# The last pair of batches keeps its rows and multiplies by two block-diagonal tables

## The diff under test

The last pair alone gets another stage 3. ScalarE copies all 128 rows of a column half of G to `end_g` high in one instruction, VectorE subtracts to `end_g` low on the same rows. ScalarE picks the two batches' 64x64 tables into the diagonal blocks of two 128x128 tables, high and low, whose other blocks GpSimd set to zero at the start. Four matmuls for a column half (G high by table high and low, then G low by both) accumulate in one of the two PSUM banks that were unused, and VectorE adds x + bias from `res` in one 128x512 instruction, of which the result is stored. The copies to `low`, the two-part sums and GpSimd's addition fall away for this pair; the picking stands on ScalarE behind the copies to `low` of the pair before. The other pairs are as before. Left out of the diff: the semaphores' declarations.

```diff
--- before.py
+++ after.py
@@ -124,6 +124,11 @@
         g_ps = [pb(f"g_ps{h}", [P, NH], fp32) for h in range(HALVES)]
         o_ps = [pb(f"o_ps{b}", [P, O], fp32) for b in range(BP)]
 
+        end_w = [sb(f"end_w_{n}", [P, P], fp32r) for n in ("hi", "lo")]
+        end_g = [sb(f"end_g_{n}", [P, O], fp32r) for n in ("hi", "lo")]
+        end_ps = [pb(f"end_ps{h}", [P, NH], fp32) for h in range(HALVES)]
         s_cond = sem("cond_loaded")
         s_table = sem("table_loaded")
         s_scale = sem("scale_loaded")
...
@@ -218,10 +226,10 @@
                     at_least(sp, s_out[t], DMA * (r + (s + 1) // SLOTS))
                     load_x(pair + 1, t)
                 if isinstance(pair, int) and pair - 2 == LAST:
-                    sp.wait_ge(s_res, PAIRS)
-                    sp.dma_start(out_pairs[LAST, :, cols(0)], res[LAST % SLOTS][:, cols(0)]).then_inc(s_last_out, DMA)
-                    sp.wait_ge(s_last_res, BP)
-                    sp.dma_start(out_pairs[LAST, :, cols(1)], res[LAST % SLOTS][:, cols(1)]).then_inc(s_last_out, DMA)
+                    for h in range(HALVES):
+                        sp.wait_ge(s_end_res, h + 1)
+                        sp.dma_start(out_pairs[LAST, :, cols(h)], res[LAST % SLOTS][:, cols(h)]
+                                     ).then_inc(s_last_out, DMA)
                 elif exists(pair - 2):
                     t = (s - 2) % SLOTS
                     sp.wait_ge(s_res, pair - 1)
@@ -240,6 +248,8 @@
                 nc.gpsimd.tensor_tensor(xt_lo[two][:, :, :], xt[two][:, :, :], xt_hi[two][:, :, :].bitcast(fp32),
                                         ALU.subtract).then_inc(s_xtlo, 1)
 
+            for n in range(2):
+                nc.gpsimd.memset(end_w[n][:, :].bitcast(fp32), 0.0).then_inc(s_end_zero, 1)
             pool.wait_ge(s_scale, DMA)
             for k in POOL_SCALES:
                 pool.wait_ge(s_wq16, k + 1)
@@ -253,13 +263,11 @@
                                         ALU.subtract).then_inc(s_xtlo if n else s_first["xt_lo"], 1)
 
             def period(pair, s, r):
-                if exists(pair - 2):
+                if exists(pair - 2) and not (isinstance(pair, int) and pair - 2 == LAST):
                     t = (s - 2) % SLOTS
                     pool.wait_ge(s_xb, pair - 1)
                     pool.wait_ge(s_both, BP * (pair - 1))
-
-                    c = cols(0) if isinstance(pair, int) and pair - 2 == LAST else slice(0, O)
-                    nc.gpsimd.tensor_tensor(res[t][:, c], res[t][:, c], both[s % TWO][:, c], ALU.add
+                    nc.gpsimd.tensor_tensor(res[t][:, :], res[t][:, :], both[s % TWO][:, :], ALU.add
                                             ).then_inc(s_res, 1)
                 if exists(pair + 1):
                     at_least(pool, s_g, HALVES * pair)
@@ -292,6 +300,19 @@
                 for b in range(BP):
                     nc.scalar.activation(gg[two][b][rows(b), cols(h)], g_ps[h][rows(b), :], ACT.Copy
                                          ).then_inc(s_ghi, 1)
+            def end_high(h):
+                act.wait_ge(s_g, HALVES * LAST + h + 1)
+                nc.scalar.activation(end_g[0][:, cols(h)], g_ps[h][:, :], ACT.Copy).then_inc(s_end_hi, 1)
+            def end_pick():
+                act.wait_ge(s_end_zero, 2)
+                for b in range(BP):
+                    c = act.value_load(cond_sb[0:1, LAST * BP + b:LAST * BP + b + 1], min_val=0, max_val=S - 1)
+                    for n in range(2):
+                        nc.scalar.activation(end_w[n][rows(b), rows(b)],
+                                             parts[rows(b), bass.ds(c, 1), n * D:(n + 1) * D].bitcast(fp32)
+                                             .rearrange("p a d -> p (a d)"), ACT.Copy).then_inc(s_end_w, 1)
 
             act.wait_ge(s_idle, 1)
             nc.scalar.activation(table_load[:, :], idle[:, 0:1], ACT.Copy)
@@ -310,12 +331,17 @@
                     nc.scalar.activation(w[:, k - ACT_LAG, :], w16[:, k - ACT_LAG, :], ACT.Copy).then_inc(s_w_act, 1)
 
             def period(pair, s, r):
+                if isinstance(pair, int) and pair - 1 == LAST:
+                    end_high(1)
+                    return
                 if exists(pair - 1):
                     g_high(pair - 1, (s - 1) % TWO, 1)
                 if exists(pair + 1):
                     at_least(act, s_g, HALVES * pair)
                     take_high(pair + 1, (s + 1) % TWO)
-                if exists(pair):
+                if isinstance(pair, int) and pair == LAST:
+                    end_high(0)
+                elif exists(pair):
                     at_least(act, s_o, BP * (pair - 1))
                     if isinstance(pair, int) and pair == 0:
                         act.wait_ge(s_table, BP * DMA)
@@ -328,18 +354,14 @@
                         act.wait_ge(s_tlo, 1)
                         act.wait_ge(s_cond, DMA)
                     pick(pair, s % TWO)
-                if isinstance(pair, int) and pair - 1 == LAST:
-                    for b in range(BP):
-                        act.wait_ge(s_last_o, b + 1)
-                        act.wait_ge(s_both, BP * LAST)
-                        nc.scalar.activation(low[rows(b), cols(0)], o_ps[b][rows(1 - b), cols(0)], ACT.Copy
-                                             ).then_inc(s_low, 1)
-                elif exists(pair - 1):
+                if exists(pair - 1):
                     for b in range(BP):
                         act.wait_ge(s_o, BP * (pair - 1) + b + 1)
                         at_least(act, s_both, BP * (pair - 2) + b + 1)
                         nc.scalar.activation(low[rows(b), :], o_ps[b][rows(1 - b), :], ACT.Copy
                                              ).then_inc(s_low, 1)
+                if isinstance(pair, int) and pair == LAST:
+                    end_pick()
 
             rounds(act, period, 1)
 
@@ -359,6 +381,18 @@
                                             gg[two][b][rows(b), cols(h)].bitcast(fp32), ALU.subtract
                                             ).then_inc(s_glo, 1)
 
+            def end_low(h):
+                dve.wait_ge(s_end_hi, h + 1)
+                nc.vector.tensor_tensor(end_g[1][:, cols(h)], g_ps[h][:, :], end_g[0][:, cols(h)].bitcast(fp32),
+                                        ALU.subtract).then_inc(s_end_lo, 1)
+            def end_sum(h):
+                end = res[LAST % SLOTS]
+                dve.wait_ge(s_xb, PAIRS)
+                dve.wait_ge(s_end_o, h + 1)
+                nc.vector.tensor_tensor(end[:, cols(h)], end_ps[h][:, :], end[:, cols(h)], ALU.add
+                                        ).then_inc(s_end_res, 1)
 
             dve.wait_ge(s_scale, DMA)
             for k in range(KT):
@@ -383,6 +417,11 @@
                     ).then_inc(s_xt if h else s_first["xt"], 1)
 
             def period(pair, s, r):
+                if isinstance(pair, int) and pair - 1 == LAST:
+                    end_low(1)
+                    for h in range(HALVES):
+                        end_sum(h)
+                    return
                 if exists(pair - 1):
                     g_low(pair - 1, (s - 1) % TWO, 1)
                 if isinstance(pair, int) and pair == 0:
@@ -392,29 +431,14 @@
                 if exists(pair + 2) and not (isinstance(pair, int) and pair == 0):
                     dve.wait_ge(s_xtlo, pair + 1)
                     transpose(pair + 2, (s + 2) % SLOTS, r + (s + 2) // SLOTS, s % TWO)
-                if exists(pair):
+                if isinstance(pair, int) and pair == LAST:
+                    end_low(0)
+                elif exists(pair):
                     g_low(pair, s % TWO, 0)
                 if isinstance(pair, int) and pair == 0:
                     dve.wait_ge(s_xtlo, 1)
                     transpose(2, 2, 0, 0)
-                if isinstance(pair, int) and pair - 1 == LAST:
-                    at_least(dve, s_res, pair - 2)
-                    for b in range(BP):
-                        dve.wait_ge(s_last_o, b + 1)
-                        dve.wait_ge(s_low, BP * LAST + b + 1)
-                        nc.vector.tensor_tensor(both[LAST % TWO][rows(b), cols(0)], o_ps[b][rows(b), cols(0)],
-                                                low[rows(b), cols(0)], ALU.add).then_inc(s_both, 1)
-                    dve.wait_ge(s_xb, PAIRS)
-                    end = res[LAST % SLOTS]
-                    for b in range(BP):
-                        dve.wait_ge(s_last_o, BP + b + 1)
-                        nc.vector.tensor_tensor(end[rows(b), cols(1)], o_ps[b][rows(b), cols(1)],
-                                                end[rows(b), cols(1)], ALU.add).then_inc(s_last_sum, 1)
-                    for b in range(BP):
-                        dve.wait_ge(s_last_sum, b + 1)
-                        nc.vector.tensor_tensor(end[rows(b), cols(1)], o_ps[b][rows(1 - b), cols(1)],
```

(25 more changed lines are left out.)

## What the kernel has to compute

```python
# x (128, 64, 1024) f32, cond (128,) in 0..15, weights (16, 64, 64) f32
# w_q (1024, 1024) int8, scale and bias (1024,) f16
W = weights[cond]                                   # one 64x64 table per batch
y = einsum('bct,bcd->bdt', x, W)
w = w_q.astype(float16) * scale[None, :]
out = x + einsum('bsi,io->bso', y, w) + bias
```

## The kernel as it stood

| | |
|---|---|
| time, median of 3 runs | 582.67 us (581.24 to 582.79) |
| span of the profiled execution, first to last instruction | 579.6 us (no separate time of this execution was recorded) |
| mean granted TensorE clock | 0.974 |
| TensorE matmul busy | 551.0 us, 95% of the span |
| VectorE, ScalarE, GpSimd busy | 429.9, 391.9, 444.0 us |
| chain that ended last | TensorE 91%, of it stage 2 81% and stage 3 10% |
| one matmul of 128x512, stage 3 | 393 ns, overlapping with its neighbours |
| one ScalarE copy of G, 64x512 | 594 ns |
| one VectorE subtraction of G, 64x512 | 689 ns |

### One profiled run, no edit

One profiled execution on the slowest core, in us unless ns is written; L12 is line 12 of the kernel. 1 busy time (PEld: TensorE's weight loads), 2 busy tenths in 40 slices (PEclk: granted clock), 3 DMA queues, 4 the chain that ended last, 5 costly groups with the idle time before them and its releaser, 6 DMA issues.

```text
span 579.6 us, 9490 instructions
## 1 busy us (share of the span) xinstructions
PE 551.0 (95%) x2320; PEld 438.6 (76%) x2320; DVE 429.9 (74%) x468; ACT 391.9 (68%) x592; POOL 444.0 (77%) x198
## 2 busy tenths in 40 slices
PE   4569999999999999999999999999999999999994
PEld 1347788888888888888888888888888888888883
DVE  1587777777777777777787777778777877777766
ACT  3546677767676776777676767767776767677664
POOL 1145977888788878878888887888787788778774
PEclk8669999999999999999999999999999999999997
DMA  2524655555565556556655665566556655665522
GB/s 86 152 93 144 203 168 184 201 187 170 198 203 176 182 196 202 172 181 203 201 167 187 205 202 163 191 204 203 166 188 203 203 169 186 203 201 169 196 86 109
DMA packets 53882, 102.86 MB, mean 177 GB/s; under 512 B 3185, under 2 KB 36978, under 8 KB 53874
## 3 DMA queue, kind: packets, MB, share of 16 engines
q1 hardware_dynamic: 53874, 102.77, 54.1%
HBM read 69.21 MB, written 33.55 MB: 177 GB/s over the span
## 4 chain that ended last, share of the span: by engine, by line
PE 91%; SPq 3%; DVE 2%; DMA 2%; issue 1%; ACT 0%; DVEq 0%; ACTq 0%
PE g_ps L431 81%; PE o_ps L458 10%; DMA xq<-in_x_dram 2%; SPq L185 2%; SPq L193 1%; DVE w L374 1%; DVE both L422 0%; DVE res L411 0%; DVE xt L352 0%; DVE gg L358 0%; DVE w L367 0%; DVE both L405 0%; ACT low L341 0%; ACT gg L293 0%; DVEq L91 0%
## 5 line engine op out<-in xcount | busy, mean ns | idle before, releaser
L431 PE MATMUL g_ps<-w,xt_hi 128*128 128x512 f32 x1024 | 408.5, 399 | 19.9 <-POOL xt_lo L252 10.4
L431 PE MATMUL g_ps<-w,xt_lo 128*128 128x512 f32 x1024 | 408.6, 399 | 0.0
L293 ACT ACTIVATE gg<-g_ps 64x512 fp32r<-64x512 f32 x256 | 152.0, 594 | 153.5 <-PE g_ps L431 150.4
L431 PEld LDWEIGHTS g_ps<-w,xt_hi 128*128 128x128 f32 x1024 | 194.1, 190 | 68.7 <-issue 12.7
L431 PEld LDWEIGHTS g_ps<-w,xt_lo 128*128 128x128 f32 x1024 | 194.8, 190 | 47.0
L358 DVE TENSOR_TENSOR gg<-g_ps,gg 64x512 fp32r<-64x512 f32 x256 | 176.4, 689 | 70.0 <-ACT gg L293 63.6
L422 DVE TENSOR_TENSOR both<-o_ps,low 64x1024 f32<-64x1024 f32 x126 | 154.0, 1222 | 53.2 <-ACT low L341 51.3
L262 POOL TENSOR_TENSOR res<-res,both 128x1024 f32<-128x1024 f32 x64 | 153.5, 2398 | 44.0 <-DVE both L422 43.1
L271 POOL TENSOR_TENSOR res<-res,bias_bc 128x1024 f32<-128x1024 f32 x64 | 138.3, 2162 | 55.0 <-DMA res<-in_x_dram 54.9
L240 POOL TENSOR_TENSOR xt_lo<-xt,xt_hi 128x1024 fp32r<-128x1024 f32 x63 | 152.3, 2418 | 18.0 <-ACT xt_hi L280 18.0
L341 ACT ACTIVATE low<-o_ps 64x1024 f32<-64x1024 f32 x126 | 127.6, 1013 | 1.6
(11 more groups left out here) (18 smaller groups left out, 19.6 us busy)
## 6 DMA issues: line engine op xcount, KB each, us to landing
xq<-in_x_dram SPq DMA_DIRECT2D x256, 128.0 KB
res<-in_x_dram SPq DMA_DIRECT2D x64, 512.0 KB, 6.9
out_dram<-res SPq DMA_DIRECT2D x63, 512.0 KB, 7.6
wq_words<-in_L_ffn_w_q_dram SPq DMA_DIRECT2D x8, 128.0 KB
table<-in_L_cond_weights_dram SPq DMA_DIRECT2D x2, 256.0 KB, 6.3
out_dram<-res SPq DMA_DIRECT2D x2, 256.0 KB, 2.0
scale_bc<-in_L_ffn_scale_dram SPq DMA_DIRECT2D x1, 256.0 KB, 3.3
bias_bc<-in_L_ffn_bias_dram SPq DMA_DIRECT2D x1, 256.0 KB, 8.1
```

The costliest lines, as they stand in the source:

```text
L293: nc.scalar.activation(gg[two][b][rows(b), cols(h)], g_ps[h][rows(b), :], ACT.Copy).then_inc(s_ghi, 1)
L431: last = nc.tensor.matmul(g_ps[h][:, :], part[two][:, k, :], w[:, k, cols(h)], start=(k == 0 and part is xt_hi), stop=(k == KT - 1 and par ...
```

## Expected

TensorE was taken to bound the kernel until about 570.4 us, then the tail, with VectorE always working. Compute gives back 3.9 us, but colliding stores leave a gain of about 2.6 us: 580.1 us, range 578.6 to 581.8.

## Measured

Run time stayed within half a per cent, down by 0.3%.

With the change the kernel took 579.96 us (median of 15 runs, 577.78 to 581.01), the kernel before 581.32 us beside it (15 runs, 580.19 to 582.79): ratio 0.997, 95% interval 0.9958 to 0.9981. The profiled execution of the change took 580.11 us with a span of 578.3 us.

A forecast was written before the change was run, and what follows sets the result against it.

The forecast's parts named there:

- Up to the last product TensorE sets the pace and the change leaves that stretch alone: Stretch until about 570.4 us: TensorE sets the pace, unchanged; the change acts only on the tail, about 6.7 us at stake.
- The split sums fall away, and compute gives back 3.9 us: Tail after the last product of G: the second sum ends at 573.2 us, where the same point was 577.1 before.
- The forecast chain: Tail's new chain: one copy of G to 571.05 us, one subtraction to 571.8, first sum to 572.5, second to 573.2.
- ScalarE's copies start earlier, VectorE is free before G is done, and the four table copies fit: Before G ends: copies to low start at 566.7 us, VectorE's sum ends at 570.2, table copies fit from 568.7 to 570.4.
- The forecast's own start, 1.0 us earlier: ScalarE's copies to low for the pair before: start 1.0 us earlier, at 566.7; VectorE's sum then ends at 570.2, not 571.33.
- The stores then collide, and 1.3 of the 3.9 us are lost: Last stores: 512 KB and twice 256 KB leave together after GpSimd's addition at 572.7 us; all lands at 576.5, against 579.1.
- The sum, 2.6 us: Whole tail: net gain of about 2.6 us, stores landing at 576.5 against 579.1 us, giving 580.1 us for the kernel.
- The longer program slows the steady loop: Steady loop: new buffers or longer program cost 0.07 us in each of 64 pairs, 4.5 us, giving 584.6; slower had chance 0.05.

## Looking back

### Why the prediction came out as it did

The main cause of the gain is the shorter chain behind the last product of G, 2.95 us to VectorE's last sum in place of 6.7. The main reason that the gain stayed at about 0.3% (579.96 us against 581.32) is a 16 KB fetch of instructions for TensorE in the middle of the last stores, which both profiles of the change have. It keeps one of 16 DMA engines for 1.5 to 1.8 us, and the kernel ends with the last packet of that engine: the tail, from the last product to the last store packet, took 7.6 and 7.9 us with it, and 5.8 us in the three profiles of the same work without it there.

- *Up to the last product TensorE sets the pace and the change leaves that stretch alone: right.* From 60 us to there TensorE is busy without a gap in both profiles.
- *The split sums fall away, and compute gives back 3.9 us: right.* From the last product to VectorE's last sum it was 6.7 us before and is 2.95 us with the change, 3.8 us less. The forecast chain was 2.8 us; VectorE waits 0.30 us for the last matmuls, which the forecast had beside its first sum.
- *ScalarE's copies start earlier, VectorE is free before G is done, and the four table copies fit: right.* VectorE's sum of the pair before ends 0.4 us ahead of the last product; before, it ended 0.9 us behind it. The picks were done 1.1 us ahead. (The forecast's own start, 1.0 us earlier, gives 570.3 us for that sum and not its 570.2, still ahead of G at 570.4.)
- *The stores then collide, and 1.3 of the 3.9 us are lost: right in size.* GpSimd's addition for the pair before ends 2.2 us behind the last product (2.3 forecast), and 1 MB leaves in one go. Without that pair's 512 KB store, and with no fetch among the stores, the tail is 4.63 us in place of 5.83, 1.2 us shorter.
- *The sum, 2.6 us: too high for the change as it is, since the fetch of instructions among the last stores was no term of it.* In the two profiles of the change the tail shrank from 8.4 us to 7.6 and 7.9. With a wait that TensorE does not need left out, which makes its program 10 instructions shorter, no fetch falls there and the tail is 5.83 us, 2.55 less than before, which is the forecast sum; that kernel took 578.62 us, ratio 0.9951. With 80 more idle instructions on TensorE the fetch comes at 565.6 us, before the last stores: tail 5.84 us, 579.09 us, ratio 0.9945. Beside it, on the same chip, the change as it is took 581.75 us, ratio 0.9992. The same wait left out of the kernel before gave 1.0005.
- *"The longer program slows the steady loop", the forecast's way to a slower kernel: not seen.* From 60 to 560 us TensorE is busy without a gap and makes 2,148 matmuls before and 2,147 after. What cost time lay not in the loop but at the very end. The change makes TensorE's program 4 instructions longer (962 against 958), and both its profiles have a fourth packet of 16 KB, taken when TensorE was at its last instructions; neither the profile of the kernel before nor that of its form without the wait has one. TensorE's last matmul had ended and one instruction of the kernel was left when it came. Whether the four instructions decide it is not shown: there are two profiles on either side, and the place of the packets moves by more than four instructions between profiles.

That the forecast of 580.1 us lay so near the first measurement, 579.96, is luck: the gain was 1.2 us smaller than forecast, and the kernel before was measured 1.35 us lower (581.32) than the 582.67 that the forecast started from, and the two nearly cancel.

The Trainium skill, on the page "Runtime: NRT & Kernel Launch", section "Instruction fetch mechanics", says that a sequencer refills its instructions in 16 KiB blocks of 256 through a DMA queue of its own and that crossing a block is mostly hidden. The traces agree on the size of the block (16,384 bytes) and roughly on the 256 (packets 255, 249 and 249 instructions apart in the changed kernel's first profile, 188 to 352 in two others), and on "hidden" for the packet at 565.6 us, which delayed one store that was not the last. They don't for the one among the last stores, which made the tail 1.7 to 2.0 us longer.

What stays open: how often the fetch falls into the tail of the change. Both profiles have it, at the same place, but the other executions were not traced; the ratios of its two comparisons, 0.997 and 0.9992, have intervals that overlap (0.9958 to 0.9981 and 0.9974 to 1.0009), and the tails of the two profiles (7.6 and 7.9 us) explain only 0.3 us of the 1.3 us between them. The first comparison is faster clear of its interval, the second isn't. Nor is it shown that all of the 2.7 us between the change and its form with 80 more instructions is the fetch: the profiles give 2.0.

### What to carry to other kernels

In a tail of a few microseconds, look in the DMA view for one engine that ends late and for packets of an instruction queue: here 10 instructions fewer on TensorE, or 80 more, took a fetch out of the last stores and 1.7 to 2.0 us off the tail. When a chain at the end is shortened, forecast what the stores then share, since here a third of the compute gain (1.2 of 3.8 us) went to the stores' queue. Repeat such a change with its program somewhat shorter and longer before it is judged, and compare the tails of the traces: the start of this kernel alone moves its time by up to 2.6 us between profiles.

### What was not expected of the hardware

A 16 KB packet of instructions takes 0.9 to 1.8 us on its DMA engine, while a 4 KB store packet takes 0.16 us, and the store packets of that engine wait: in the changed kernel that engine sent its last one 1.74 us behind the others. In one trace the fetch also went with an issue of 2.26 us for the last store, in place of 0.79 without a fetch; in the other trace with the fetch the issue took 0.78, and whether the fetch held it wasn't tried. The point at which TensorE's blocks are fetched moves by tens of instructions between traces, so a kernel whose program ends near such a point may have the fetch in its tail in one execution and not in another. The spreads of the times don't show it: 2.5 us in 7 runs with 40 instructions more, but 1.1 us in 5 runs with 10 fewer and 2.8 us in 5 runs of that same program with one store left out.
